# Layernorm and transposes issued as two separate steps, one tile apart, in two stages of a transformer block

**Profile.** How to read it: one execution, slowest core, us unless ns; L and a number is a source line. 1 busy time by engine, 2 the same in 40 slices (tenths; PEclk the granted TensorE clock), 3 DMA queues, 4 the chain that set the end, 5 groups by cost and what they waited for, 6 DMA issues and landing times.

```text
span 7672.5 us, 65319 instructions; the slowest of 8 cores (7654.8 to 7672.5 us)
## 1 busy us (share of the span) xinstructions
PE 4429.5 (58%) x20288; PEld 1961.0 (26%) x20288; DVE 1720.5 (22%) x2744; ACT 2500.2 (33%) x4418; POOL 1323.5 (17%) x611
## 2 busy tenths in 40 slices
PE   3666666632222222222257899799899965555555
PEld 1222222210000000000023444344344432222222
DVE  0222222212222222222200222133133212222212
ACT  0444444412333333333332333233233322222222
POOL 1121212224443444444400000000000000000000
PEclk8888888865566565555578999999999987777777
DMA  4111111132211111111122011022112211111110
GB/s 125 71 71 71 72 71 73 69 106 74 74 66 70 68 70 56 50 57 58 41 57 55 34 54 57 29 90 91 55 64 91 72 36 46 41 39 46 41 39 30
DMA packets 183210, 475.80 MB, mean 62 GB/s; under 512 B 51149, under 2 KB 51278, under 8 KB 182868
## 3 DMA queue, kind: packets, MB, share of 16 engines
q1 hardware_dynamic: 98740, 295.19, 11.9%
q10 hardware_dynamic: 84128, 176.45, 5.9%
HBM read 295.12 MB, written 176.42 MB: 61 GB/s over the span
## 4 chain that ended last, share of the span: by engine, by line
PE 47%; ACT 19%; DVE 12%; POOL 10%; issue 5%; DMA 3%; ACTq 1%; DVEq 0%; POOLq 0%; SPq 0%
PE PC L999 13%; PE PA L906 6%; PE PB L906 6%; PE PB L693 5%; PE PA L416 4%; DVE st L191 3%; PE PA L846 3%; PE PB L865 3%; ACT L208 3%; PE PT L186 2%; PE PC L1048 2%; POOL p2F L662 2%; POOL p2D L665 2%; POOL p2H L703 2%; POOL g_bf L447 2%
## 5 line engine op out<-in xcount | busy, mean ns | idle before, releaser
L999 PE MATMUL PC<-v_res,pt_sb 128*128 128x512 bf16 x4096 | 995.1, 405 | 285.3 <-ACT pt_sb L986 280.1
L186 PE MATMUL PT<-s_id,xn2b 128*128 128x128 bf16 x512 | 64.8, 306 | 1123.1 <-ACT xn2b L212 1123.1
L1060 POOL TENSOR_TENSOR s_out<-zs,x3b 128x1024 f32<-128x1024 f32 x32 | 74.9, 2342 | 3692.3 <-DVE zs L1055 3692.3
L999 PEld LDWEIGHTS PC<-v_res,pt_sb 128*128 128x128 bf16 x4096 | 416.0, 103 | 813.5 <-issue 412.2
L906 PE MATMUL PA<-kT_res,qT_t 128*128 128x512 bf16 x2048 | 471.6, 384 | 28.4 <-ACT P_bf L943 22.5
L906 PE MATMUL PB<-kT_res,qT_t 128*128 128x512 bf16 x2048 | 462.9, 379 | 0.0
L693 PE MATMUL PB<-W_eff,xn2T 128*128 128x512 bf16 x1024 | 348.2, 515 | 88.0 <-ACT xn2T L686 88.0
L186 PEld LDWEIGHTS PT<-s_id,xn2b 128*128 128x128 bf16 x512 | 49.5, 137 | 1178.4 <-issue 1178.4
L447 POOL TENSOR_TENSOR g_bf<-delta_f,s_B1bc 128x1024 bf16<-128x1024 f32 x64 | 150.1, 2345 | 1153.6 <-ACT delta_f L438 1153.6
L416 PE MATMUL PA<-W_dd,xnT 128*128 128x512 bf16 x1024 | 330.0, 493 | 0.0
L703 POOL TENSOR_TENSOR p2H<-p2G,p2F 128x1024 f32<-128x1024 f32 x64 | 149.6, 2337 | 861.6 <-DVE p2G L700 861.6
(11 more groups left out here) (164 smaller groups left out, 6925.4 us busy)
## 6 DMA issues: line engine op xcount, KB each, us to landing
sc_z<-zs ACTq DMA_DIRECT2D x96, 512.0 KB, 4.7
zl<-sc_z SPq DMA_DIRECT2D x96, 512.0 KB, 5.0
xb<-x SPq DMA_DIRECT2D x64, 512.0 KB, 3.4
sc_delta<-delta_f ACTq DMA_DIRECT2D x64, 512.0 KB, 2.7
sc_res<-res_f ACTq DMA_DIRECT2D x64, 512.0 KB, 2.6
p2A<-x SPq DMA_DIRECT2D x64, 512.0 KB, 4.7
p2B<-sc_delta SPq DMA_DIRECT2D x64, 512.0 KB, 5.0
p2C<-sc_res SPq DMA_DIRECT2D x64, 512.0 KB, 5.9
```

What stands on the lines that cost most here:

```text
L186: e.transpose(o, i_, s_id[:, :]),
L999: mpv = sch.add("tensor", lambda e, jj=j, nn=n, pp=p: e.matmul(PC[:, nn * 512:(nn + 1) * 512], pt_sb[pp][:, jj, :], v_res[:, jj * 1024 + n ...
```

**Timings so far.**

| what | value |
|---|---|
| time, median of 3 runs | 7676.97 us (7675.13 to 7678.59) |
| profiled execution | 7674.08 us; span of its slowest core 7672.5 us |
| cores | 7654.8 to 7672.5 us, granted clock 0.778 or 0.779 |
| busy over the span | PE 58%, ScalarE 33%, VectorE 22%, GpSimd 17% |
| projection stage, 300 to 1600 us | PE 857.51, DVE 282.14, ACT 529.05, POOL 265.37 us busy (POOL x119); granted clock 0.84 |
| FFN stage, 1800 to 3800 us | PE 494.74, DVE 504.61, ACT 670.61, POOL 823.12 us busy (POOL x352); granted clock 0.59 |
| attention stage, 4000 to 7600 us | PE 2784.15, DVE 824.19, ACT 1136.76 us busy; granted clock 0.88 |
| eight transposes of one tile (L186) | 1.01 us, in both stages |
| 16 matmuls of one tile, projection stage | L416 4.58 and 5.64, L430 3.62, L458 3.62 us |
| copy of xnT by VectorE (L405) | 0.69 us |
| delta_f (L423) of the tile whose m_bf is shown below | starts at 945.33 us |

**Task.**

```python
x = x + attn_a(layernorm(x))      # gated scan
x = x + ffn(layernorm(x))
x = x + attn_b(layernorm(x))      # softmax attention
x = x + ffn(layernorm(x))

def attn_a(x, W_proj, A, Bp, D, W_delta, b_delta):
    delta, Bs, Cs, residual = jnp.split(x @ W_proj.T, 4, axis=-1)
    delta = softplus(delta @ W_delta.T + b_delta)
    dA = jnp.exp(delta * A1) * B1
    dB = jnp.cumsum(delta * B1, axis=1)
    uC = jnp.sum(x * Cs, axis=1, keepdims=True)
    Csum = jnp.sum(Cs, axis=1, keepdims=True)
    return dA * uC + dB * Csum + residual * D

def ffn(x):                        # W_eff = W + low-rank part
    return x @ W.T + b + x @ lilora_weight.T
```

**Change tried.**

`p1A` is split into `p1Aln` (layernorm) and `p1Atp` (transposes and the copy to `xnT`), and `p2B` loses its layernorm to `p2Bln`. In the projection stage the layernorm still goes three tiles ahead, the transposes now two tiles ahead; in the FFN stage the layernorm goes two tiles ahead and the transposes, as before, one. Nothing else moves.

```diff
-            def p1A(i):
+            def p1Aln(i):
                 p = i % 3
                 q3 = i % 3
-                PTt = PT1 if i % 2 == 0 else PT2
...
                 mxn = ln(xb[p], xn_bf[q3], st1[q3], tuple(w_x))
                 mk[("xn_c", i)] = mxn
-                mtp = transposes8(PTt, xn_bf[q3], (SM(mxn), VM(mk.get(("xnTev", i - 2), 0))))
+
+            def p1Atp(i):
+                q3 = i % 3
+                PTt = PT1 if i % 2 == 0 else PT2
+                mtp = transposes8(PTt, xn_bf[q3],
+                                  (SM(mk[("xn_c", i)]), VM(mk.get(("xnTev", i - 2), 0))))
                 mk[("tp", i)] = mtp
                 mev = sch.add("vector", lambda e, qq=q3, pt=PTt: e.tensor_copy(
                     xnT[qq][:, :, :], pt[:, :, :]), (TM(mtp),), inc=("v", 1))
...
                 if i < 3:
-                    p1A(i)
+                    p1Aln(i)
+            p1Atp(0)
+            p1Atp(1)
             for i in range(NT):
                 p1B(i)
...
                 if i + 3 < NT:
-                    p1A(i + 3)
+                    p1Aln(i + 3)
+                if i + 2 < NT:
+                    p1Atp(i + 2)
...
+            def p2Bln(i):
+                p = i % 2
+                q3 = i % 3
+                mxn2 = ln(F_[q3], xn2b[p], st2[p], (GM(mk2[("x1", i)]),
+                                                   TM(mk2.get(("tp2", i - 2), 0))))
+                mk2[("xn2", i)] = mxn2
+
             def p2B(i):
                 p = i % 2
                 q3 = i % 3
                 PTx = PT1 if p == 0 else PT2
-                mxn2 = ln(F_[q3], xn2b[p], st2[p], (GM(mk2[("x1", i)]),
-                                                   TM(mk2.get(("tp2", i - 2), 0))))
+                mxn2 = mk2[("xn2", i)]
...
             p2A(2)
+            p2Bln(0)
+            p2Bln(1)
             p2B(0)
             for i in range(NT):
                 p2C(i)
                 if i + 3 < NT:
                     p2loads(i + 3)
                     p2A(i + 3)
+                if i + 2 < NT:
+                    p2Bln(i + 2)
                 if i + 1 < NT:
                     p2B(i + 1)
```

**Predicted.** Projection tiles run as one chain with no engine full, TensorE's matmuls queued behind transposes awaiting a layernorm. Projection 380 us plus FFN 25 us make 405 off 7677: about 7270 us, between 7200 and 7335, faster with 0.95.

**Outcome.** The edit saved 5.6% of the run time.

| | before | after |
|---|---|---|
| time, us | 7676.97, median of the first three runs; 7675.13 the lowest | 7281.95, median of 10 runs; 7276.74 the lowest |
| ratio | | 0.9444, interval 0.9411 to 0.9478 |
| span of the profiled execution, us | 7672.5 | 7280.3 |
| projection turn, mean of 63, us | 21.95 | 16.33 |
| FFN turn, mean of 63, us | 33.75 | 33.14 |

The account below looks back on a forecast made before the run.

Parts of the forecast that it names:

- The layernorm leaves the chain of the projection turn: Projection stage: transposes take a tile normalised one turn earlier; turn 21.85 to about 15.7 us, 380 us over 62 tiles.
- The mis-sized term: Projection stage, end of m_bf to delta_f: transposes 1.01 us, first projection 3.6 to 4.6 us; delta_f near 961.1, not 966.90.
- The bound of VectorE: Projection stage: VectorE ends the layernorm at 959.86, copies for 0.69 us until 960.6, just ready in time for delta_f.
- FFN stage: 1.2 us of wait saved: FFN stage: copy xn2T no longer waits for the transposes, 1.2 us per tile at most, 75 us in all.
- The give-back: FFN stage: the 16 matmuls start after no work, at the slow pace taking 6.8 us instead of 5.2.
- The way to the other side: Layernorm keeps the projection turn at 21.85 us, FFN matmuls all slow, 0.4 us more per tile: 7702 us; slower 0.02.
- The sum, 405 us: Whole kernel: projection and FFN savings together, 405 us off 7677, about 7270 us; attention stage untouched.
- the projection term: Projection stage's saving: turn 6.1 us less, over 62 tiles 380 us.
- the FFN term: FFN stage's net saving: 0.4 us per tile, 25 us.

**Why the prediction was right.**

The main cause: TensorE had stood 5.2 us a tile in the projection stage, waiting with eight transposes for the layernorm of a tile three ahead, while the next tile's matmuls, queued behind them, had their operand (its copy had been issued two turns before). With the change it transposes a tile whose layernorm is a turn old. The kernel after took 7281.95 us instead of 7676.97, 395 us less (over nine runs of each the ratio is 0.9444, interval 0.9411 to 0.9478); with that one wait put back, in the order of after, it took 7628 to 7641 us in seven of ten runs, and the turn from delta_f to delta_f went from 16.33 to 22.00 us (21.95 before). In the Trainium skill, the page "TensorE: Matmul & The Clock Gate" says in its Part 2, "Step-by-step: what each phase is for", that only weight loads are pulled ahead in TensorE's queue while matmuls stay in program order; these traces agree, as in the kernel before ready matmuls stood behind waiting transposes for 5.43 us:

```profile
938.70 1.01 PE L186 MATMUL PT<-s_id,xn_bf 128*128 128x128 bf16 x8 [5.43 <-ACT xn_bf L212]
...
939.51 5.64 PE L416 MATMUL PA<-W_dd,xnT 128*128 128x512 bf16 x16
```

Point by point:

- *The layernorm leaves the chain of the projection turn, which falls from 21.85 to 15.7 us, 380 us over 62 tiles.* Right in its mechanism. The stage lost 354.5 us; the turn became 16.33 us. The prediction's own parts, 6.1 us up to delta_f and 9.7 us from there, add to 15.8 us, not 15.7: a slip of some 6 us in the sum.
- *The mis-sized term: the first projection's matmuls and what stands ahead of them, 3.6 to 4.6 us and 1.01 us, from the end of m_bf to delta_f 6.1 us.* The prediction had the matmuls end 5.8 to 6.8 us after m_bf and took a value near the low end. In the commoner kind of turn of the kernel after (45 of 64 tiles) delta_f started 6.9 us after m_bf (800.10 to 807.02): column sums of 1.06 us instead of 0.59, then matmuls of 4.38 us at a granted clock that was 0.50 (1.2 GHz) at their start and 1.00 (2.4 GHz) later. The bound of VectorE was read rightly: where the clock stayed high, the copy xnT ends the wait, delta_f starts 6.0 us after m_bf (833.27 to 839.24) and the turn is 15.64 us, so for 19 of 64 tiles. With seven matmuls added in the 1.73 us gap ahead of the column sums of m_bf, the clock stayed at 1.00, the turn was 15.63 us and the kernel took 7234 us.
- *How much of the gain is clock?* The prediction did not ask. In the kernel before, order unchanged, with TensorE's idle stretches filled with matmuls nobody reads, the turn was 20.19 us at clock 1.00 and the time 7562 to 7565 us. The order alone is therefore worth 20.19 - 15.63 = 4.56 us a tile at full clock, 287 us; of the 1.76 us that the clock cost before, the change itself regained 1.06 (0.70 are left), 67 us. This divides the 354.5 us with the order taken at full clock; taken at the lower one, the shares would differ.
- *FFN stage: 1.2 us of wait saved, part of it given back by slower matmuls, net 0.4 us a tile, 25 us.* Right in its mechanism; the net was 33.75 - 33.14 = 0.61 us, 38.5 us. The FFN part alone took 7641 us, 36 us off. The give-back was estimated at 0.8 us a tile and measured 0.58 in the mean (from the copy's start to the start of the add that follows the matmuls, 6.83 us before and 7.41 after). It is the clock: with sixteen matmuls run ahead of the real ones these took 3.61 us, and the kernel took 7125 us in one run of five (7281 to 7491 in the others).
- *The way to the other side: the layernorm, on VectorE's and ScalarE's queues with delta_f, holds the turn at 21.85 us, and all FFN matmuls are slow.* The layernorm does bound the turn through VectorE's queue, but at 15.64 us; the FFN matmuls were not all as slow as in the shown tile (from the copy's start to the add 7.73 us there, 6.27 to 8.12 over all tiles), and the stage came out 0.61 us a tile faster.
- *The sum, 405 us.* 395 us measured; the projection term 26 too large, the FFN term 13 too small.

The clock levels read from short stretches of the kernel after, two in a projection turn, one of low-clock FFN matmuls:

```profile
802.90:804.00 1.10, 1.10 (x4) 0.45 (x3) 0.16 (x1) 0.79 (x1) 0.00 (x0) 0.50 0.00 0
804.20:806.80 2.60, 2.60 (x14) 1.17 (x12) 0.85 (x2) 1.74 (x3) 0.00 (x0) 1.00 0.00 0
...
2222.00:2227.00 5.00, 5.00 (x13) 1.79 (x12) 0.00 (x0) 0.00 (x0) 0.00 (x0) 0.50 0.30 120
```

At 0.50 weight loads start 0.43 us apart (2222.17 and 2222.60, one for each matmul); at 1.00 the sixteen matmuls that start at 834.73 are followed by the next sixteen at 838.18, 0.216 us for each. The same page of the Trainium skill, "TensorE: Matmul & The Clock Gate", gives in its Part 1, "Wait — 56ns, not 53.3ns?", 426.7 ns from start to start at 512 columns on the low clock and 215.7 ns on the high one; the traces agree.

**What to carry to other kernels.**

Where an engine runs in order, look for an instruction that waits for something recent while work behind it is ready; issue it a turn later, so that it meets data already there, and take the new bound from the next queue (here VectorE's copy behind the layernorm). Where this leaves TensorE's matmuls to start after an idle stretch, part of the saving goes to the low clock; filling the stretch with matmuls nobody reads shows how much. Look for the same pattern on the other engines too: here the copy xn2T, ready 17 us before it ran, is left behind a layernorm on ScalarE.

**What the runs showed of the hardware beside this.**

- Work with no reader shortened the kernel in its best runs: 16 matmuls per FFN tile brought it from 7281.95 to 7125.45 us (one run of five), and 7 per projection tile to 7234 us (three of six). The medians of all their runs, 7364.81 and 7296.68 us, are above 7281.95, so a gain on average is not shown.
- The clock fell although TensorE was busy for 749 of 900 us (granted 0.92). Ahead of the fall it had 0.6 us of work between two waits, for g_bf (up to 1.8 us) and m_bf (up to 2.0 us). With the second gap filled it stayed at 1.00 for the whole stretch. The waits do not tell which turns are slow: 0.76 and 1.73 us stood ahead of matmuls of 4.38 us (802.47) and of 3.62 us (834.73) alike, and what decides it is not shown.
- Transposes follow the clock: eight took 1.06 us in the slow turn and 0.61 us with the clock at 1.00.
